# PV work of two attentions cut into other pieces: 512 queries at every second unit, and causal own-query work last

## What was changed

The first attention's PV work comes in two pieces of 512 queries for each key block, at the second and the fourth of the block's four units (before: four pieces of 256, one at every unit), and in two steps of 512 behind the last unit (before four of 256). In the causal attention the block's own 128 queries, which GpSimd clears, come as a piece of their own behind the others, and only that piece waits for the clearing. The PSUM start flag and the signal move to the pieces that now come first and last.

```diff
-            lo = P * (j - 1) if causal else 0
-            at = [lo + (N - lo) // P * part // of_block * P for part in (share, share + 1)]
-            steps.append((u, j - 1, *at) if j > 0 else (u, None, 0, 0))
+            unmasked = P * j if causal else 0
+            at = [unmasked + (N - unmasked) // P * part // of_block * P for part in (share, share + 1)]
+            if not causal:
+                at = [BANK * (share // 2), BANK * (share // 2 + share % 2)]
+            ranges = [tuple(at)] if at[0] < at[1] else []
+            if causal and share == of_block - 1:
+                ranges.append((unmasked - P, unmasked))
+            steps.append((u, j - 1, ranges) if j > 0 else (u, None, []))
         tail = P * (NT - 1) if causal else 0
-        quarter = max(P, (N - tail) // 4)
-        steps += [(None, NT - 1, lo, lo + quarter) for lo in range(tail, N, quarter)]
+        quarter = max(P, (N - tail) // 2)
+        steps += [(None, NT - 1, [(lo, lo + quarter)]) for lo in range(tail, N, quarter)]
-        width = [(len(todo_s[u][1]) * (N - todo_s[u][2]) if u is not None else 0) + 4 * (hi - lo)
-                 for u, _, lo, hi in steps]
+        width = [(len(todo_s[u][1]) * (N - todo_s[u][2]) if u is not None else 0) + 4 * sum(hi - lo for lo, hi in ranges)
+                 for u, _, ranges in steps]
...
                 def sums(n, b, hg, j, lo, hi):
-                    if causal:
+                    own = causal and lo == P * j
+                    if own:
                         pe.wait_ge(s_masked, NT * n + j + 1)
                     else:
                         pe.wait_ge(s_exp, EXP_0 + SU * n + through[j])
-                    if j == 0 and lo == 0:
+                    begins = [P, BANK] if causal else [0, BANK]
+                    if j == 0 and lo == begins[0]:
                         pe.wait_ge(s_os, OS_0 + n)
...
-                                          prob[:, j % 2, g, c0:c1], start=(j == 0 and c0 % BANK == 0),
+                                          prob[:, j % 2, g, c0:c1], start=(j == 0 and c0 in begins),
...
-                    if hi == N:
+                    if own if causal else hi == N:
                         x.then_inc(s_pv, 1)
...
-                    for i, (u, j, lo, hi) in enumerate(steps):
+                    for i, (u, j, ranges) in enumerate(steps):
...
-                        if j is not None:
+                        for lo, hi in ranges:
                             sums(n, b, hg, j, lo, hi)
```

## The program it belongs to

```python
x = x + attn_a(layernorm(x))     # 16 heads of 16, full softmax over 1024 keys, plus bias
x = x + ffn(layernorm(x))
x = x + attn_b(layernorm(x))     # 16 heads of 16, 4 key heads, causal
x = x + ffn(layernorm(x))

# attn_a, per batch element and head
scores = q @ k.T / 4 + gate[:, None] * pos_bias     # 1024 x 1024
out = softmax(scores) @ v
# attn_b: the same without bias, with scores of later keys set to -inf
```

## Baseline

| what | value |
|---|---|
| median of 3 runs | 1149.76 us (1149.63 to 1154.03) |
| the profiled execution | 1150.67 us; span of its slowest core 1148.9 us |
| first attention, PV matmuls | 170.5 to 645.9 us, x2048 |
| second attention, PV matmuls | 827.1 to 1076.1 us, x1344 |
| 500 to 600 us | TensorE busy 95.09, VectorE 72.48, ScalarE 80.05 of 100 us, clock granted 1.00 |
| 900 to 950 us | TensorE busy 48.02, VectorE 40.99, ScalarE 29.38 of 50 us, clock granted 1.00 |
| mean near add, L1325 | 609 ns |
| mean maxima reduction, L1271 | 688 ns |

### One profiled run, no edit

The page is one execution under the profiler, slowest core; times in us unless marked ns, Lnnn a source line. Parts: engine busy times, 40 slices in busy tenths (PEclk is TensorE's granted clock), DMA queues, the critical chain, the costliest instruction groups (busy, mean ns, idle before and its releaser), DMA issues. The chain is left out here.

```text
span 1148.9 us, 19011 instructions; the slowest of 8 cores (1129.6 to 1148.9 us)
## 1 busy us (share of the span) xinstructions
PE 935.4 (81%) x6956; PEld 368.3 (32%) x6956; DVE 760.2 (66%) x1641; ACT 637.9 (56%) x797; POOL 417.0 (36%) x452
## 2 busy tenths in 40 slices
PE   2982759999998989898998747685799999998742
PEld 1550313333332323232332434332233333332431
DVE  4643827677686868576764287737788888882186
ACT  1443638687787878687877412212266566566311
POOL 5234416466565647465547410102011111111210
PEclk9986859899999999899998867656699999998866
DMA  7499991171715345261121320144211232301221
GB/s 152 42 222 214 151 151 23 40 118 39 113 43 97 60 74 80 45 78 45 43 70 58 107 82 32 45 95 105 36 31 28 41 48 47 47 13 54 61 91 59
DMA packets 68178, 85.53 MB, mean 74 GB/s; under 512 B 21699, under 2 KB 40979, under 8 KB 67860
## 3 DMA queue, kind: packets, MB, share of 16 engines
q1 hardware_dynamic: 63844, 79.46, 36.1%
q10 hardware_dynamic: 3744, 4.59, 1.3%
q0 software_dynamic: 496, 0.26, 0.1%
HBM read 61.48 MB, written 21.77 MB: 72 GB/s over the span
## 5 line engine op out<-in xcount | busy, mean ns | idle before, releaser
L1192 POOL TENSOR_TENSOR Anear<-Agates,tabs 128x484 f32<-128x484 f32 (+2 forms) x256 | 240.5, 941 | 213.6 <-DVE Asc L1325 204.2
L1249 ACT ACTIVATE Aprob<-Asc 128x1024 f32<-128x1024 f32 x256 | 259.9, 1019 | 27.5 <-DVE Asc L1325 25.9
L1325 DVE TENSOR_TENSOR Asc<-Asc,Anear 128x484 f32<-128x484 f32 (+2 forms) x256 | 155.9, 609 | 125.2 <-PE Asc L1384 117.5
L1249 ACT ACTIVATE Cprob<-Csc 128x1024 f32<-128x1024 f32 (+4 forms) x176 | 149.9, 871 | 119.3 <-PE Csc L1376 118.9
L1275 DVE TENSOR_REDUCE Cmx<-Cmp 128x1 f32<-128x512 f32 (+3 forms) x276 | 174.3, 660 | 41.2 <-PE Cmp L1462 23.9
L1226 ACT ACTIVATE Aabove<-Amp 128x512 f32<-128x512 f32 x232 | 138.5, 597 | 111.5 <-PE Amp L1394 110.6
L1271 DVE CUSTOM_DVE_ANT_0 Aabove<-Amp,Aabove 128x512 f32<-128x512 f32 x232 | 159.6, 688 | 42.2 <-PE Amp L1397 41.1
L1491 PE MATMUL Aop<-Aprob,values 128*17 128x256 f32 x2048 | 161.0, 394 | 7.2 <-ACT Aprob L1249 6.4
L1166 POOL TENSOR_SCALAR_AFFINE_SELECT Cprob<-Cprob 128x512 f32<-128x512 f32 x64 | 40.6, 634 | 246.7 <-ACT Cprob L1249 246.7
L1394 PE MATMUL Amp<-tabsb,item 128*128 128x242 bf16 (+2 forms) x464 | 105.5, 270 | 0.0
L1384 PE MATMUL Asc<-AQA,AKA 99*128 99x512 bf16 (+9 forms) x440 | 99.5, 331 | 6.7 <-ACT Aprob L1249 6.3
(11 more groups left out here) (243 smaller groups left out, 1280.3 us busy)
## 6 DMA issues: line engine op xcount, KB each, us to landing
Agates<-gate SPq DMA_DIRECT2D x16, 1024.0 KB, 6.8
AQA<-q SPq DMA_DIRECT2D x35, 128.0 KB
o<-group_out SPq DMA_DIRECT2D x64, 64.0 KB, 2.2
item<-o SPq DMA_DIRECT2D x4, 1024.0 KB, 5.3
tabs<-skew SPq DMA_DIRECT2D x32, 121.0 KB, 11.7
AKA<-k SPq DMA_DIRECT2D x30, 128.0 KB
CQA<-q SPq DMA_DIRECT2D x30, 128.0 KB
q<-parts SPq DMA_DIRECT2D x4, 768.0 KB, 11.1
```

The source lines that it names most:

```text
L1192: pool.tensor_tensor(near[:, u % 2, 0:hi - lo], gates[:, g, lo:hi], tabs[:, hg * G + g, place], ALU.mult).then_inc(s_prod, 1)
L1249: act.activation(prob[:, j % 2, heads[0]:heads[-1] + 1, lo:], score_view(u, heads, lo), ACT.Exp).then_inc(s_exp, 1)
L1325: vec.tensor_tensor(sc[:, u % 2, lo:hi], sc[:, u % 2, lo:hi], near[:, u % 2, 0:hi - lo], ALU.add).then_inc(s_near, 1)
```

## On the chip

New time over old: 1.0385, so slower.

The kernel after takes 1203.04 us (median of four executions, 1195.54 to 1225.21) against 1151.89 us for the kernel before beside it. The ratio of undisturbed executions is 1.0385, 95% interval 1.0314 to 1.0456: slower. The median holds two executions disturbed on one die, which the ratio leaves out; by the ratio the time is about 1196 us (1.0385 x 1151.89).

The account below looks back on a forecast made before the run. TensorE was taken to pace the first attention. A loss of 63 us there, some of it hidden in early groups, less about 4 us gained in the second attention, led to 1203 us, range 1152 to 1232.

Parts of the forecast that it names:

- A pair with a late Relu at 4.25 us: First attention, both maxima units in the long step: Relu waits behind the short step's Exp, 4.25 us against 3.34.
- the maxima matmuls that remain behind the Relu: First attention, a pair with two maxima units in its long step: matmuls between Relu and PV, put at 0.45 us.
- Nine us a group, 63 us in seven groups: First attention: each group gets 9 us longer from uneven steps, 63 us over the seven groups with maxima.
- eight pairs with a late Relu: First attention, each group: eight pairs with both maxima units in the long step, charged 0.9 us each.
- the four pairs with one unit in each step: First attention, each group: four pairs with a maxima unit in both steps, charged 0.3 us each.
- The 1.6 us for the pair with three maxima units: First attention: one pair in each group has three maxima units, adding 1.6 us to the group.
- Pairs with one unit each wait for the reduction, 3.6 us: First attention: the short step waits for VectorE's 0.69 us reduction, so such a pair takes about 3.6 us.
- The larger piece saves 0.13 us a pair: First attention: a 512-query PV piece holds TensorE about 0.98 us, saving 0.13 us a pair, 15 us over 112 pairs.
- The second attention, 4 us gained: Second attention: the mask wait mostly goes, extra pieces cost 7 us, a net gain of about 4 us.
- The wait for GpSimd's mask: Second attention: TensorE's wait for GpSimd's mask, 11.6 us before, was to mostly go.
- The 7 us for extra 128-query pieces: Second attention: one more 128-query piece a block costs about 0.13 us, 7 us over 56.
- early groups that hide some: First attention: early, DMA-loaded groups may hide some of the 63 us; the prediction gave no size for it.

## Review

### Why the prediction was right, and where its sizes were off

**The main cause.** The change makes steps of very uneven width in the first attention, and the maxima units are spread by width, so in eight of a group's fourteen pairs of steps both units land in the long one. ScalarE works in program order: it does the short step's Exp, which waits for the scores and for VectorE's add of the bias near the diagonal ("near add"), ahead of a Relu whose input is ready, and TensorE stands behind that Relu with PV and the next scores still to come. With one Relu put back ahead of the Exp, and TensorE, VectorE and GpSimd left in their orders, the kernel took 1.007 times the time before in place of 1.0385, and the first attention's PV stretch 484.6 us in place of 528.0 (475.2 before). The prediction forecast this chain, and it held.

The Trainium skill says in "PSUM — Partial Sum Buffer", section "Engine vs sequencer instructions", that ScalarE's queue is strict FIFO and that TensorE's matmuls start and complete in program order. This trace agrees: the Relu at 426.31 stood behind an Exp of 1.02 us though its input was complete at about 425.3.

**A pair with a late Relu at 4.25 us.** It measured 4.41 us late in a group and about 4.6 us early. The prediction put the maxima matmuls that remain behind the Relu at 0.45 us; they took 0.56 us (426.96 to 427.52), about as much as the whole maxima unit had held TensorE before (0.57 us). Two matmuls that had started together now ran one after the other, because only the second waited for the Relu; that the first ran ahead of the wait saved nothing.

**Nine us a group, 63 us in seven groups.** The first attention's stretch grew by 52.8 us, so this sum was too large. Its groups grew by 7.7 us on average in the middle of the stretch, by about 4 us in the first, and the last group, without maxima, became about 1 us shorter. Two terms were mis-sized. The prediction charged 0.9 us to eight pairs with a late Relu; seven have one, since the eighth holds the last unit of the group (3.39 us against 3.27 before). Of the seven, the six that were read in one group lost 0.9 to 1.1 us. With the Relu put back the stretch gave up 43.4 us, 0.89 us for each of the 7 x 7 = 49 pairs. And it charged 0.3 us to each of the four pairs with one unit in each step, which lost 0.1 us (next paragraph). The 1.6 us for the pair with three maxima units came as forecast: 5.12 us against 3.54.

**Pairs with one unit each wait for the reduction, 3.6 us.** They took 3.66 to 3.73 us, near the forecast, but the forecast compared them with 3.34 us, which two steps took late in a group. At their own place two steps had taken 3.55 to 3.64 us. TensorE's wait for VectorE's reduction grew from 4.7 to 28.1 us in all and stayed when the Relu was put back. It is likely a part of the 9.4 us that remained, together with the 1.6 us of the pair with three units, but no run isolated it.

**The larger piece saves 0.13 us a pair.** The hold of 0.98 us was right, the reason was not. The prediction ascribed the saving to the size; two pieces of 256 made in one go held TensorE for 0.99 us, and the kernel with them took 1.043 times the time before. What is saved is one visit of TensorE to PV between other matmuls.

The Trainium skill, in "TensorEngine Tiling (Array Packing)", section "Key Properties", says that changing the tiling mode drains TensorE. PV is the one product here laid out in four column strips, and 0.13 us per visit fits that, though no run here changed the layout itself, so this reason is not shown.

**The second attention, 4 us gained.** With its part alone the kernel took 0.9947 of the time before, and the stage became 6.0 us shorter. The wait for GpSimd's mask fell from 11.6 to 1.1 us, about as forecast. The 7 us for extra 128-query pieces were wrong: the own piece stands right behind another in the same step, where the fixed cost is not paid again (256 and 128 queries in one go held TensorE for 0.77 us, as one piece of 384 had). A wait that the prediction did not name, for the shift parts that VectorE makes of the row maxima, took 4.8 us in their place.

**The time.** 1203 us was forecast and 1203.04 us measured, but that is partly luck: by the ratio the time is about 1196 us. The terms of the forecast add up to a loss of 59 us (63 less 4), of which it took off about 6 us for early groups that hide some; the two stages lost 46.7 us.

### What to carry to other kernels

Where one list of steps sets the order on all engines, a change of what one engine does in a step also moves the others' work: look at what is spread by a width or a share before costing the change, and write down each engine's order for one period. An engine that is busy for only 69% of a stretch, as ScalarE was here (366.6 of 535 us), can set the time if its program order puts a long instruction ahead of a short one that the pacing engine waits for; moving that one instruction brought the loss from 3.9% to 0.7%. Here merging PV pieces paid by fewer visits to PV, not by the size of the matmul, and the uneven steps that came with it cost more.

### What the hardware showed that was not expected

- A PV piece of 256 queries alone holds TensorE for 0.56 us; two in a row 0.99 us and one of 512 0.98 to 0.99 us. The fixed part is paid per visit to PV, not per matmul: 1024 matmuls of 512 or 2048 of 256 gave stretches of 528.0 and 525.8 us.
- The granted clock hardly reacted: over the first attention TensorE was busy for 94% of the time before (445.2 of 476 us) and for 85% after (454.3 of 535 us), and the mean granted clock on these two cores was 0.97 and 0.96, where 1.00 is the upper of its two levels.
